# The rests of one feed-forward weight subtracted by GpSimd instead of by TensorE and ScalarE

## The edit

GpSimd subtracts the rest of `w_hid` in four instructions of 128x512, between `gains("A", 1)` and `gains("C", 2)`; TensorE and ScalarE keep the pieces of `w_gate` and of `w_in`. TensorE waits for the new semaphore where it waited for the last piece, and in the feed-forward.

```diff
-        s_rest, s_lo1, s_less = sem("s_rest"), sem("s_lo1"), sem("s_less")
+        s_rest, s_lo1, s_less, s_hid = (sem(f"s_{a}") for a in ("rest", "lo1", "less", "hid_rests"))
...
-        rests = [("w_in", i) for i in range(3)] + [(name, i) for name in ("w_gate", "w_hid") for i in range(4)]
-        rest_banks = {"w_in": (0, 1, 2), "w_gate": (2, 3), "w_hid": (2, 3)}
+        rests = [("w_in", i) for i in range(3)] + [("w_gate", i) for i in range(4)]
+        rest_banks = {"w_in": (0, 1, 2), "w_gate": (2, 3)}
...
             gains("A", 1)
+
+            pool.wait_ge(s_hi, split_of[1, "w_hid"])
+            for c in range(DC):
+                for f in range(2):
+                    cut = slice(f * FF // 2, (f + 1) * FF // 2)
+                    pool.tensor_tensor(w_hid[1][:, c, cut], staged_hid[:, c, cut], w_hid[0][:, c, cut], ALU.subtract).then_inc(s_hid, 1)
             gains("C", 2)
...
             pe.wait_ge(s_scores, 1)
             rest(3, len(rests))
             pe.wait_ge(s_lo1, len(rests))
+            pe.wait_ge(s_hid, 2 * DC)
             pe.wait_ge(s_low_out, low_out["u"])
             pe.wait_ge(s_vch, mark["C", "inverse"])
...
-                            pe.wait_ge(s_lo1, rest_of["w_hid"])
+                            pe.wait_ge(s_hid, FC // 2)
```

More of the change, by code:

```diff
@@ L444, in cond_resid_kernel @@
         PIECE = 2 * D
-        rests = [("w_in", i) for i in range(3)] + [(name, i) for name in ("w_gate", "w_hid") for i in range(4)]
-        rest_banks = {"w_in": (0, 1, 2), "w_gate": (2, 3), "w_hid": (2, 3)}
-        rest_of = {name: max(k for k, piece in enumerate(rests) if piece[0] == name) + 1 for name in ("w_in", "w_gate", "w_hid")}
+        rests = [("w_in", i) for i in range(3)] + [("w_gate", i) for i in range(4)]
+        rest_banks = {"w_in": (0, 1, 2), "w_gate": (2, 3)}
+        rest_of = {name: max(k for k, piece in enumerate(rests) if piece[0] == name) + 1 for name in ("w_in", "w_gate")}
         def rest_piece(k):
@@ L455, in rest_piece @@
             else:
-                src, (hi, lo) = (staged_gate, w_gate) if name == "w_gate" else (staged_hid, w_hid)
+                src, (hi, lo) = staged_gate, w_gate
                 flat = [a.rearrange("p c f -> p (c f)")[:, PIECE * i:PIECE * (i + 1)] for a in (src, hi[:, :, :], lo[:, :, :])]
```

## The computation

```python
def _L0_cond_ref(x, spectral_coeff, rank_coeff, input_basis, mode_to_rank, output_basis):
    mtr = _orthogonalize_mode_to_rank(mode_to_rank).astype(x.dtype)   # Cholesky of the gram matrix + 1e-4
    proj = jnp.einsum('bsd,kd->bsk', x, input_basis) * spectral_coeff[:, None, :]
    hidden = jnp.einsum('bsk,kr->bsr', proj, mtr) * rank_coeff[:, None, :]
    return jnp.einsum('bsr,ro->bso', hidden, output_basis)

def _L1_cond_ref(x, t, ...):
    x = x + _attention(_tc_rmsnorm(x, t, g1w, g1b, b1w, b1b), Wq, Wk, Wv, Wo)
    h = _tc_rmsnorm(x, t, g2w, g2b, b2w, b2b)
    return x + (jax.nn.silu(h @ gate_w.T) * (h @ hid_w.T)) @ out_w.T    # gate_w, hid_w: 1024 x 256

x = x + _L0_cond_ref(...); x = x + _L1_cond_ref(...); x = x + _L2_cond_ref(...); x = x + _L3_cond_ref(...)
```

## The kernel as it stood

| | |
|---|---|
| time, median of 2 runs | 261.9 us (259.99 to 263.81) |
| the profiled execution: its own time | 259.62 us |
| its span on the slowest core | 257.5 us (cores: 255.4 to 257.5) |
| TensorE matmuls busy | 212.2 us, 82% |
| VectorE busy | 188.3 us, 73% |
| ScalarE busy | 118.5 us, 46% |
| GpSimd busy | 62.2 us, 24% |
| granted TensorE clock, mean of a core | 0.902 to 0.921 of full speed |
| chain that ended last, by engine | PE 53%, DVE 28%, ACT 9%, issue 6%, POOL 2% |

### Profiler output for the unedited kernel

The page is one execution under the profiler, slowest core; times in us unless marked ns, Lnnn a source line. Parts: engine busy times, 40 slices in busy tenths (PEclk is TensorE's granted clock), DMA queues, the critical chain, the costliest instruction groups (busy, mean ns, idle before and its releaser), DMA issues.

```text
span 257.5 us, 4732 instructions; the slowest of 8 cores (255.4 to 257.5 us)
## 1 busy us (share of the span) xinstructions
PE 212.2 (82%) x1516; PEld 150.6 (58%) x1519; DVE 188.3 (73%) x887; ACT 118.5 (46%) x259; POOL 62.2 (24%) x86
## 2 busy tenths in 40 slices
PE   0667599985978599879999999999989888888880
PEld 0623234543966465548999978876765665444350
DVE  1999999964389998544554689738975899988253
ACT  1033236745520534881523411684487126758930
POOL 8801100032000000110450000132591213735513
PEclk9999856996595758979999999999999999989998
DMA  4799860000146000000000600065006006000002
GB/s 91 202 285 301 206 219 4 0 4 3 69 185 237 1 1 4 3 3 0 3 0 0 225 22 3 4 244 165 1 4 246 4 1 244 5 3 1 3 0 81
DMA packets 10622, 19.81 MB, mean 77 GB/s; under 512 B 1952, under 2 KB 4196, under 8 KB 10086
## 3 DMA queue, kind: packets, MB, share of 16 engines
q1 hardware_dynamic: 10598, 19.51, 23.5%
HBM read 9.45 MB, written 0.52 MB: 39 GB/s over the span
## 4 chain that ended last, share of the span: by engine, by line
PE 53%; DVE 28%; ACT 9%; issue 6%; POOL 2%; DMA 1%; SPq 0%; ACTq 0%; DVEq 0%; POOLq 0%
PE bank L1408 9%; DVE rowmax L667 8%; PE bank L1368 8%; PE bank L1270 7%; PE bank L1421 6%; ACT work L1112 4%; PE bank L1353 4%; PE bank L1390 3%; PE bank L1188 3%; PE bank L1336 2%; DVE raw L525 2%; DVE raw L533 2%; DVE raw L531 2%; DVE c1t L664 2%; DVE work L529 2%
## 5 line engine op out<-in xcount | busy, mean ns | idle before, releaser
L1112 ACT ACTIVATE work<-bank 128x512 f32<-128x512 f32 x84 | 44.7, 613 | 15.4 <-PE bank L1353 10.8
L667 DVE TENSOR_REDUCE rowmax<-bank 128x2 f32<-128x512 f32 x64 | 39.5, 677 | 0.9 <-PE bank L1336 0.9
L1353 PE MATMUL bank<-qs,ks 64*128 64x256 f32 x192 | 23.8, 338 | 6.5 <-DVE rowmax L667 3.3
L1368 PE MATMUL bank<-work,vp 128*32 128x256 f32 x384 | 27.8, 427 | 1.6 <-ACT work L1135 1.3
L1336 PE MATMUL bank<-ks,qs 63*128 63x256 f32 x192 | 23.9, 343 | 5.8 <-DVE rowmax L667 1.7
L1353 PEld LDWEIGHTS bank<-qs,ks 64*128 64x128 f32 x192 | 15.6, 201 | 17.2 <-issue 7.4
L1336 PEld LDWEIGHTS bank<-ks,qs 63*128 63x128 f32 x192 | 16.8, 212 | 13.2 <-issue 5.0
L664 DVE CUSTOM_DVE_ANT_0 c1t<-bank,big_q 128x256 bf16<-128x256 f32 x64 | 22.9, 420 | 0.1
L686 DVE STREAM_TRANSPOSE raw<-bank 128x512 f32<-128x512 f32 x12 | 8.6, 714 | 18.1 <-PE bank L1368 18.1
L1368 PEld LDWEIGHTS bank<-work,vp 128*32 128x32 f32 x384 | 12.2, 119 | 11.4 <-issue 4.1
L888 POOL TENSOR_TENSOR work<-work,big_k 128x512 f32<-128x512 f32 x12 | 13.6, 1160 | 19.7 <-ACT work L1110 19.7
(11 more groups left out here) (250 smaller groups left out, 491.3 us busy)
## 6 DMA issues: line engine op xcount, KB each, us to landing
qs<-parts SPq DMA_DIRECT2D x18, 256.0 KB, 2.5
ks<-parts SPq DMA_DIRECT2D x18, 256.0 KB, 2.8
staged_in<-in_w_in SPq DMA_DIRECT2D x2, 768.0 KB, 5.8
parts<-in_w_gate SPq DMA_DIRECT2D x1, 1024.0 KB, 11.6
parts<-in_w_hid SPq DMA_DIRECT2D x1, 1024.0 KB, 13.8
w_down<-in_w_down SPq DMA_DIRECT2D x1, 1024.0 KB, 10.4
staged_in<-in_w_in SPq DMA_DIRECT2D x1, 1024.0 KB, 11.9
w_out<-in_w_out SPq DMA_DIRECT2D x3, 256.0 KB, 9.3
```

Of the source, the lines that this page charges most:

```text
L667: a = dve.tensor_reduce(tops.rearrange("p (t a) -> p t a", a=1), bank[:, :].rearrange("p (t s) -> p t s", t=TC), AX, ALU.max)
L1112: act.activation(tile, scores, ACT.Exp, scale=HD ** -0.5).then_inc(L.probs.of(b), 1)
L1353: m = pe.matmul(bank[h][:, c * S:(c + 1) * S], of.ks[at, column, c * P:(c + 1) * P], of.qs[at, column, :], start=not lowered[h], stop=(not ...
L1368: m = pe.matmul(pv_bank[HW * i:HW * (i + 1), (k % 2) * S:(k % 2 + 1) * S], of.vp[:, c, DC * (j % HALF) + j // HALF, :], probs_tile(n, b, j ...
```

## Expected

The prediction took TensorE's pieces of the second weight to bound the product's start, with the pivot loop close behind. A 1.6 us gain, weighed against a possible half-clock cost, left about 1 us net: 260.8 us, 8 times in 10 between 258.4 and 263.2 us.

## Measured

The kernel after takes 264.87 us (median of 43 runs: 42 of 263.8 to 265.58 us and one of 279.38). The kernel before takes 263.84 us (median of 42 runs), but its times lie at two levels: eight runs took 259.45 to 260.19 us, two 262.8 and 263.3 us, the other 32 took 263.6 us or more. Against the eight runs of the lower level alone (median 259.88 us) it costs 5.0 us, against the 32 of the upper one (median 264.06 us) 0.8 us. The last experiment shows what the upper level is. No run of the kernel after is at the lower level.

The account below looks back on a forecast made before the run.

Parts of the forecast that it names:

- They end nothing: Ahead of the first layer, GpSimd's subtractions run from 47.5 to about 52.2 us, ahead of the pivots, delaying nothing.
- The prediction's rival: Second pivot loop: GpSimd's reads slow overlapping steps by a fifth, 0.9 us; with the full 3 us of half clock, about 264.2 us.
- A gain of 1.6 us at the product: Product with the inverse, ahead of the first layer: starts at 54.5 us instead of 56.1, behind the pivot loop's transpose.
- Half clock would eat part of it: TensorE idles from about 51.1 to 54.5 us; a clock drop costs twelve matmuls 3 us, about half hidden.
- 1 us of net gain: Ahead of the first layer: the 1.6 us gain weighed against the possible half-clock cost, about 1 us net.

Follow-up runs that it names:

- The last experiment: The kernel before, unchanged, profiled once more: 264.35 us; a run of the same kernel beside it took 260.78 us.

## Looking back

### Why the prediction was wrong

The main cause: GpSimd's four subtractions (128x512, two inputs each) held VectorE's pivot loop. Four pivot instructions that take 0.14 to 0.24 us took 1.05 to 1.33 us, each until a GpSimd instruction had ended, and the loop took 28.35 us instead of 24.22 on core 0. The product with the inverse waits for that loop. With memsets in place of the subtractions, all waits left as they were, the loop was back at 24.2 us and the kernel took 261.24 us instead of 264.87. In the kernel before with only these four subtractions added, the loop took 28.36 us too; its time of 264.81 us is about the 264.42 us of the kernel before beside it, which at this upper level is as late through a core whose TensorE is at half clock.

- **"They end nothing", of GpSimd's subtractions: the step that failed.** The prediction placed them by their own end (about 52.2 us, before the pivots) and took them as free. They ended early, at about 50 us, and were not waited for; what they cost was VectorE's time while they ran, 4.1 us. An engine that nobody waits for was on the path through what it held. The trace that the prediction was read from had such a hold: near its end a VectorE addition of two SBUF tensors took 0.81 us beside a GpSimd addition and 0.43 us alone on core 0, and as much on the others.
- **The hold, as a risk: right in kind, far too small.** The prediction's rival was 0.9 us, pivot steps slowed by a fifth. Measured were 4.1 us. A slowdown by a factor was the wrong form: made one instruction, the subtraction of 4.54 us stretched one pivot instruction to 4.51 us and left the rest alone. The bound to take was GpSimd's whole busy time, the 4.56 us of the same work in a later layer. The Trainium skill, page SBUF — State Buffer, section "SBUF: two separate sides", calls the port pair that VectorE and GpSimd share "an exclusive lock, not a bandwidth split", taken by VectorE instructions with two SBUF inputs against a GpSimd instruction that reads SBUF. The traces agree: holds that end with GpSimd's instruction (1.05 to 1.33 us, and 4.51 us), none on RECIPROCAL and STREAM_SHUFFLE (0.14 and 0.18 us), none where one input lies in PSUM (0.48 us beside GpSimd, 0.47 alone), none from a memset. No run here has a GpSimd instruction held by VectorE.
- **A gain of 1.6 us at the product: right on one kind of core only.** It was read from core 0 of the trace, whose pieces (the rests that TensorE makes and ScalarE copies) ended at 56.05 us. In the same trace cores 1, 2, 3, 5, 6 and 7 began the product at 54.39 to 54.82 us, right behind the pivot loop; for them TensorE's pieces had been off the path all along. All eight began the first layer between 61.45 and 61.85 us.
- **Half clock would eat part of it: right, but weighed too low.** With no hold and no pieces of the second weight, core 0 began the product 1.35 us earlier and the first layer 0.4 us later than before. The twelve matmuls of 256 columns between the loop and the first layer took 5.6 us instead of 3.04, and the stretch from the product to the first layer 7.23 us instead of 5.48. That is 1.75 us, near the prediction's own figure of half of 3 us. It took the drop for uncertain and kept 1 us of net gain; in the trace of before, six of the eight cores were at 0.50 from 57 to 60 us already.
- **The base.** The 261.9 us from which the prediction started was the median of two runs, 259.99 and 263.81, one at each level of the kernel before. At the upper level one core has its TensorE at half clock during the pieces (0.50 from 36 to 54 us on core 2 of a run of 264.35 us; its last copy ended at 62.0 us and not 51.6 to 56.3 as on the others). There the change does take about 4 us off that core (its first layer began at 63.56 us in the kernel with memsets, and at 67.54 in the one before), and gives them back through the pivot loops of all cores: medians of 264.06 us for the upper level and 264.87 us after. In the traced run of the lower level no core has that delay (all pieces ended by 56.1 us), so there is no such gain, and against that level (median 259.88 us) the change costs 5.0 us.

In sum: on core 0 the first layer began at 65.88 us instead of 61.58, 4.3 us later. The slowest cores of the two profiled executions are 6.0 us apart (263.5 and 257.5 us). Their first layers began at 66.88 and 61.58 us, 5.3 us apart: 4.1 is the loop, 0.9 a later start of that loop, 0.25 the half clock net of the earlier product. The last 0.7 us lies behind the first layer's start, and no run here isolates it. Why one core stays at half clock for 18 us while its neighbours leave it at 36 us is open too.

### What to carry to other kernels

Before work goes to GpSimd, ask what VectorE does at that moment. If it is a serial chain of small two-input instructions that read SBUF alone, price GpSimd's two-input instructions at their whole duration on VectorE's path; cutting them smaller hardly helps (the loop lost 3.6 us with sixteen instructions and 4.1 with four). Large GpSimd instructions with a single input were not tried. Read who gates a join on every core, not on the slowest alone: here six cores of eight waited for another engine than the one that the page's chain named. And when two runs of a kernel differ by more than a per cent, find out what the levels are before pricing a change against their middle.

### What was not expected of the hardware

- No sign that GpSimd is held in turn. Its four subtractions beside the pivot loop took 1.26 to 1.27 us each; in the kernel before, an addition of the same shape with VectorE idle took 1.29 us. Cut into sixteen they took 6.65 us in all (a median of 446 ns each) instead of 4.95 (four) or 4.54 (one). By these figures each further instruction adds an estimated 0.14 us: (4.95 - 4.54) / 3 and (6.65 - 4.54) / 15 both give it.
- Not every VectorE instruction is held. In the kernel before, beside GpSimd's subtraction of 4.56 us, two VectorE instructions with one input in a PSUM bank took 0.41 and 0.42 us, as without it, and a STREAM_TRANSPOSE within SBUF kept its 0.20 us beside a GpSimd addition. TENSOR_SCALAR on a single SBUF tensor was held (1.34 and 1.38 us instead of 0.34).
- A GpSimd memset of 128x512 in the same place held nothing: four of them took 1.91 us and the pivot instructions beside them kept 0.14 to 0.24 us.
- A TensorE busy for 5.69 to 6.00 us of each stretch of 6 us was granted only half clock (0.50, 1.2 GHz) for 18 us on one core, after an idle stretch of 4.61 us that ended at 30.20 us. Another core of the same execution was at full clock from 36 us. The Trainium skill, page TensorE: Matmul & The Clock Gate, section "What's actually happening", says that the gate follows how busy the engine has been lately and has two levels; the trace agrees on the levels, and shows beside it that the return can come some 18 us apart on two cores that run the same program.
